# The first two pairs of output rows computed block by block without Strassen, and three token tiles loaded in quarters

## The diff under test

Pairs 0 and 1 of the first layer are taken out of the Strassen loop. Each is computed as four output blocks, 16 matmuls a block (`std`), 64 a pair: blocks 11 and 21 need the tokens of tiles 0 to 3 alone and are placed among the transposes of tiles 4 to 6; blocks 12 and 22 follow the transposes of tile 7. ScalarE copies each block to a staging buffer, and `std_store` stores both pairs. The Strassen loop begins with pair 2. The weights of pairs 0 and 1 are now loaded behind X tiles 3 and 5. Tiles 0, 1 and 7 are loaded in four transfers of 512 features each, with a semaphore each, and the four statistics instructions of such a tile wait for one quarter each. Tile 1 is normalised by ScalarE instead of VectorE, tile 3 by VectorE in two halves instead of GpSimd, and the copies out of PSUM are shared out anew between VectorE and ScalarE.

```diff
@@ -112,6 +115,7 @@
     c_xl = [ctr(f"xl{i}") for i in range(NT)]
+    c_xq = {(j, q): ctr(f"xq{j}{q}") for j in (0, 1, 7) for q in range(4)}
     c_k = [ctr(f"k{i}") for i in range(2)]
...
@@ -177,10 +181,17 @@
-        tk_x = {}
+        tk_x, tk_xq = {}, {}
         tk_norm = {}
...
         def load_x(j):
+            if (j, 0) in c_xq:
+                for q in range(4):
+                    tk_xq[(j, q)] = sp.do(
+                        lambda e, q=q: e.dma_start(xt(j)[:, q * 512:(q + 1) * 512],
+                                                   dram["X"][j * 128:(j + 1) * 128, q * 512:(q + 1) * 512]),
+                        c_xq[(j, q)], 16)
+                return
             tk_x[j] = sp.do(lambda e: e.dma_start(xt(j), dram["X"][j * 128:(j + 1) * 128, :]),
...
@@ -221,7 +232,7 @@
             toks = [None, None]
-            for a in ((1, 0) if g == 0 else (0, 1)):
+            for a in (0, 1):
                 sp.need(*[gran[x] for x in range(g0 + a * gn // 2, g0 + (a + 1) * gn // 2)])
...
@@ -305,17 +316,22 @@
             load_x(j)
+            if j in (3, 5) and next_w[0] < NS:
+                load_ready(-1, 1 + next_w[0])
         load_ready(-1, 4)
...
         TRB = {(0, 0): 0, (0, 1): 1, (1, 0): 2, (1, 1): 3, (2, 0): 4, (2, 1): 5, (3, 0): 6, (3, 1): 7,
-               (4, 1): 0, (5, 1): 1, (7, 1): 2, (4, 0): 3, (6, 1): 4, (5, 0): 5, (6, 0): 6, (7, 0): 7}
+               (4, 1): 4, (4, 0): 5, (5, 1): 6, (5, 0): 7, (6, 1): 4, (6, 0): 5, (7, 1): 6, (7, 0): 7}
         evac_of = {}
+        def x_toks(j):
+            return [tk_x[j]] if j in tk_x else [tk_xq[(j, q)] for q in range(4)]
...
             sbase = j * 32
-            dve.need(tk_x[j])
             for q in range(4):
+                dve.need(tk_xq[(j, q)] if (j, q) in tk_xq else tk_x[j])
                 t = dve.do(lambda e, q=q: e.bn_stats(sST[:, sbase + q * 6:sbase + q * 6 + 6],
...
@@ -345,8 +361,8 @@
             sbase = j * 32
-            for q in (1, 0):
-                dve.need(tk_rstd[j], tk_x[j], tk_tr[j - 4])
+            for q in ((0, 1) if j < 4 else (1, 0)):
+                dve.need(tk_rstd[j], *x_toks(j), tk_tr.get(j - 4))
                 tk_norm[j] = dve.do(lambda e, q=q: e.tensor_scalar(
...
@@ -447,77 +463,117 @@
             evac_tr(j, q, line)
+        tk_std, tk_open = {}, {}
+        def std(g, blk, order=(0, 1)):
+            i, j = int(blk[0]) - 1, int(blk[1]) - 1
+            bank = 2 * g + i
+            pe.need(bank_tok.get(bank))
+            pe.need(tk_wr[g][i])
+            for b in order:
+                pe.need(*[evac_of[(4 * j + t, b)] for t in range(4)])
+                rhs = xn[f"{b + 1}{j + 1}"]
+                for k in range(8):
+                    st0, last = b == order[0] and k == 0, b == order[1] and k == 7
+                    def mm(e, k=k, st0=st0, last=last, rhs=rhs, c0=raw_at[g] + (2 * i + b) * 1024 + k * 128):
+                        return e.matmul(ps[bank][:], sW[:, c0:c0 + 128], rhs[:, k * TH:(k + 1) * TH],
+                                        start=st0, stop=last, skip_group_check=True)
+                    tk = pe.do(mm, c_pe if last else None)
+            tk_std[(g, blk)] = tk
+        def std_out(g, blk, place):
+            bank = 2 * g + int(blk[0]) - 1
+            s, q = place
+            act.need(tk_std[(g, blk)])
+            bank_tok[bank] = tk_open[(g, blk)] = act.do(
+                lambda e: e.activation(stg(s, q), ps[bank][:], AF.Copy, bias=0.0, scale=1.0), c_act)
         S(0)
         R(0)
         S(1)
+        negmean_dve(1)
+        N(0)
         R(1)
-        N(0)
+        N_act(1)
         transposes(0)
         S(2)
         negmean_dve(2)
-        N(1)
         transposes(1)
-        E(0, 0)
-        E(0, 1)
         R(2)
         N_act(2)
         transposes(2)
         S(3)
-        E(1, 0)
         R(3)
-        norm(3, pool, c_pool)
+        E(0, 0, dve)
+        E(0, 1, dve)
+        E(1, 0, dve)
         E(1, 1)
         E(2, 0)
+        E(2, 1)
+        norm_halves(3)
+        transposes(3)
+        E(3, 0, dve)
+        E(3, 1, dve)
+        std(0, "11")
         S(4)
         negmean_dve(4)
         R(4)
         N_act(4)
-        transposes(4)
         S(5)
         negmean_dve(5)
         R(5)
+        std_out(0, "11", (2, 0))
         N_act(5)
+        std(0, "21")
+        transposes(4)
+        std(1, "11")
+        transposes(5)
         S(6)
         negmean_dve(6)
+        E(4, 1)
         R(6)
+        std_out(0, "21", (2, 2))
+        E(4, 0, dve)
         N_act(6)
-        E(2, 1, dve)
-        transposes(3)
-        transposes(5)
         S(7)
-        E(3, 0, dve)
+        E(5, 1)
         R(7)
-        E(4, 1)
-        E(5, 1)
+        std(1, "21")
+        transposes(6)
+        E(5, 0, dve)
         norm_halves(7)
-        w_sum(0, 2)
-        transposes(6)
+        transposes(7)
+        std_out(1, "11", (2, 1))
         E(6, 1)
-        transposes(7, (1,))
-        E(7, 1)
+        E(6, 0)
+        E(7, 1, dve)
+        E(7, 0, dve)
+        std_out(1, "21", (2, 3))
+        std(0, "12", (1, 0))
+        std_out(0, "12", (0, 2))
+        std(0, "22", (1, 0))
+        std_out(0, "22", (0, 0))
+        std(1, "12")
+        std_out(1, "12", (0, 3))
+        std(1, "22")
+        std_out(1, "22", (0, 1))
         gran[8] = gran[9] = tk_norm[6]
         gran[10] = gran[11] = tk_norm[7]
-        load_ready(-1, 5)
-        w_sum(0, 5)
-        w_sum(1, 2)
-        w_sum(1, 5)
-        for t in range(4):
-            tile_form(1, t)
-        w_sum(0, 1)
-        E(3, 1)
-        E(4, 0)
-        E(5, 0)
+        for g in range(NS):
+            gran[2 * g] = gran[2 * g + 1] = tk_std[(g, "22")]
+        load_ready(-1, 6)
         for si in range(3):
             form[(si, 2)], form_tok[(si, 2)] = xn["11"], [evac_of[(3, 0)]]
             form[(si, 5)], form_tok[(si, 5)] = xn["22"], [tk_evac["22"][-1]]
-        product((0, 2), 0, 2, 1, 0, [bank_tok[1], *tk_evac["11"]])
-        transposes(7, (0,))
-        E(6, 0, dve)
-        E(7, 0, dve)
-        product((0, 5), 0, 5, 0, 0, [bank_tok[0]])
-        product((1, 2), 0, 2, 4, 1, [bank_tok[4]])
-        product((1, 5), 0, 5, 3, 1, [bank_tok[3]])
-        pe.need(*[bank_tok[x] for x in (2, 5, 6, 7)])
+        for t in range(4):
+            tile_form(1, t)
+        w_sum(NS, 5)
+        w_sum(NS, 2)
+        w_sum(NS, 1)
         for t in range(4):
             tile_form(3, t)
...
@@ -525,9 +581,10 @@
         def late_forms():
+            done = [tk_std[(g, "22")] for g in range(NS)]
             f_sum(0, 6, xn["12"], xn["12"], xn["11"], False, F16, 2, 4096,
-                  [form_tok[(0, 3)][-1], tk_evac["12"][-1]])
-            f_sum(0, 7, xn["21"], xn["21"], xn["22"], False, F16, 2, 4096, [form_tok[(0, 4)][-1]])
+                  [form_tok[(0, 3)][-1], *tk_evac["12"], *done])
+            f_sum(0, 7, xn["21"], xn["21"], xn["22"], False, F16, 2, 4096, [form_tok[(0, 4)][-1], *done])
             for si in (1, 2):
...
@@ -636,6 +693,17 @@
                 lambda e: e.dma_start(stg(g % 3).rearrange("p (b t) -> p b t", b=4), s), c_zl[g % 3], 16)
+        def std_store():
+            d = dram["X1S"][:, :].rearrange("p (b k t) -> p b k t", b=4, k=16)
+            for s, blks, sel in ((2, ("11", "21"), slice(0, 4, 3)), (0, ("22", "12"), slice(1, 3))):
+                pool.need(*[tk_open[(g, b)] for b in blks for g in range(NS)])
+                for g in range(NS):
+                    tk_store[s - 3 if s else 0] = pool.do(
+                        lambda e, s=s, g=g, sel=sel: e.dma_start(
+                            d[:, sel, g, :], stg(s).rearrange("p (b g t) -> p b g t", b=2, g=2)[:, :, g, :]),
+                        c_st[s], 16)
...
@@ -679,12 +747,11 @@
             a, b, c = banks(g)
-            if g > 1:
-                product((g, 5), si, 5, a, g, [tk_c22.get(g - 2)])
-                product((g, 2), si, 2, b, g, [tk_c11.get(g - 2), tk_s2.get(g - 2)])
+            product((g, 5), si, 5, a, g, [tk_c22.get(g - 2), bank_tok.get(a)])
+            product((g, 2), si, 2, b, g, [tk_c11.get(g - 2), tk_s2.get(g - 2), bank_tok.get(b)])
             if between is not None:
                 phase_c(between)
-            product((g, 1), si, 1, c, g, [tk_e.get(g - 2)])
+            product((g, 1), si, 1, c, g, [tk_e.get(g - 2), bank_tok.get(c)])
             n = FM[si]["nk"] * 128
...
@@ -709,7 +776,9 @@
-        for g in range(NG):
+        std_store()
+        early_forms()
+        for g in range(NS, NG):
             si, p = pairs[g]
...
@@ -736,23 +805,21 @@
                 phase_a(g)
-                if g > 0:
+                if g > NS:
                     phase_c(g - 1)
                 snap_b(g)
-                if 0 < g < NG - 1:
+                if g < NG - 1:
                     w_sum(g + 1, 5)
...
                 make_d(g)
-                if g == 0:
-                    early_forms()
                 if g + 1 < NG:
...
                 w_sum(g, 7)
-                if g == 0:
```

(10 more changed lines are left out.)

## The program it belongs to

```
xn = layernorm(x)                       # x: 8192 tokens x 2048
xz = xn @ W_in.T                        # W_in: 8192 x 2048
x1, z = split(xz)                       # 4096 each
x1 = x1 @ conv_w.T                      # 4096 x 4096
attn = (x1 * D * silu(z)) @ W_out.T     # W_out: 2048 x 4096
h = relu(xn @ W1.T + b1)                # W1: 4096 x 2048
h = relu(h @ W2.T + b2)                 # W2: 4096 x 4096
ffn = h @ W3.T + b3                     # W3: 2048 x 4096
out = x + attn + ffn
```

## Baseline

| | before |
|---|---|
| time, median of 3 runs | 1794.38 us |
| profiled execution, its own time | 1794.6 us |
| span of its slowest core (1) | 1793.0 us |
| spans of the eight cores | 1790.0 to 1793.0 us |
| TensorE busy | 1760.9 us (98%) |
| VectorE busy | 875.1 us (49%) |
| ScalarE busy | 241.5 us (13%) |
| GpSimd busy | 156.9 us (9%) |
| chain that ended last | TensorE 97%, DMA 1%, VectorE 1% |

### Profiler output for the unedited kernel

How to read it: one execution, slowest core, us unless ns; L and a number is a source line. 1 busy time by engine, 2 the same in 40 slices (tenths; PEclk the granted TensorE clock), 3 DMA queues, 4 the chain that set the end, 5 groups by cost and what they waited for, 6 DMA issues and landing times.

```text
span 1793.0 us, 24710 instructions; the slowest of 8 cores (1790.0 to 1793.0 us)
## 1 busy us (share of the span) xinstructions
PE 1760.9 (98%) x9984; PEld 976.1 (54%) x9984; DVE 875.1 (49%) x1108; ACT 241.5 (13%) x374; POOL 156.9 (9%) x175
## 2 busy tenths in 40 slices
PE   3999999999999999999999999999999999999999
PEld 2444444444444444444444444444444888888888
DVE  7744444444444674444444753333333643266443
ACT  5111122222222200000000011111111100000000
POOL 1000000000000000000000000000000111122221
PEclk9999999999999999999999999999999999999999
DMA  9355545544448533333444922333335766897553
GB/s 292 121 152 165 154 143 161 165 143 151 141 132 258 180 134 128 119 113 134 141 141 147 299 81 98 115 118 117 118 105 182 250 142 134 197 260 145 115 113 55
DMA packets 64624, 271.70 MB, mean 152 GB/s; under 512 B 6528, under 2 KB 24448, under 8 KB 49024
## 3 DMA queue, kind: packets, MB, share of 16 engines
q1 hardware_dynamic: 31552, 169.88, 30.5%
q0 software_dynamic: 32416, 91.76, 19.2%
q10 hardware_dynamic: 544, 8.47, 1.6%
HBM read 211.37 MB, written 67.11 MB: 155 GB/s over the span
## 4 chain that ended last, share of the span: by engine, by line
PE 97%; DMA 1%; DVE 1%; issue 0%; ACT 0%; SPq 0%; DVEq 0%; ACTq 0%
PE ps L299 75%; PE ps L868 21%; DVE sST L319 1%; DMA sW<-WO 1%; DMA sF<-X 1%; ACT sM L375 0%; ACT sF L416 0%; PE ps L396 0%; DVE sW L246 0%; DVE sST L322 0%; DVE sF L413 0%; DVE sM L979 0%; DVE sM L341 0%; SPq L184 0%; DVEq L73 0%
## 5 line engine op out<-in xcount | busy, mean ns | idle before, releaser
L299 PE MATMUL ps<-sF,sW 128*128 128x512 bf16 (+1 forms) x6272 | 1356.3, 379 | 0.8 <-ACT sF L416 0.6
L299 PEld LDWEIGHTS ps<-sF,sW 128*128 128x128 f16 x6272 | 613.7, 98 | 741.9 <-issue 4.0
L246 DVE TENSOR_TENSOR sW<-sW 128x1024 f16<-128x1024 f16 (+1 forms) x480 | 440.5, 949 | 166.1 <-DMA sW<-W 123.9
L868 PE MATMUL ps<-sW,sF 128*128 128x256 f16 x3584 | 391.9, 273 | 0.4 <-DVE sW L246 0.3
L868 PEld LDWEIGHTS ps<-sW,sF 128*128 128x128 bf16 x3584 | 350.6, 98 | 41.9 <-issue 0.9
L562 DVE TENSOR_TENSOR sM<-ps,sM 128x512 f32<-128x512 f32 x80 | 55.2, 690 | 331.0 <-ACT sM L557 331.0
L618 DVE TENSOR_TENSOR sM<-ps,sM 128x512 f32<-128x512 f32 (+1 forms) x160 | 109.9, 688 | 119.0 <-PE ps L299 118.8
L557 ACT ACTIVATE sM<-ps 128x512 f32<-128x512 f32 x80 | 47.8, 597 | 601.8 <-PE ps L299 578.2
L246 DVE TENSOR_TENSOR sF<-sF 128x2048 bf16<-128x2048 bf16 (+2 forms) x94 | 104.2, 1170 | 2.0 <-DMA sF<-H2S 1.3
L911 POOL DMA_DIRECT2D OUT<-sM x62 | 74.2, 1238 | 294.1 <-DVE sM L962 119.9
L599 ACT ACTIVATE sM<-sM,sCN 128x512 bf16<-128x512 f32 x64 | 46.1, 722 | 243.4 <-DVE sM L618 243.3
(11 more groups left out here) (35 smaller groups left out, 215.9 us busy)
## 6 DMA issues: line engine op xcount, KB each, us to landing
sW<-W SPq DMA_DIRECT2D x48, 1024.0 KB, 9.7
sW<-WC SPq DMA_DIRECT2D x32, 1024.0 KB, 7.5
sW<-WX SPq DMA_DIRECT2D x32, 512.0 KB, 6.8
sW<-WZ SPq DMA_DIRECT2D x32, 512.0 KB, 6.0
sW<-W SPq DMA_DIRECT2D x32, 512.0 KB, 5.8
sW<-WO SPq DMA_DIRECT2D x16, 1024.0 KB, 8.7
OUT<-sM POOLq DMA_DIRECT2D x62, 256.0 KB, 5.3
X1S<-sM POOLq DMA_DIRECT2D x16, 512.0 KB, 7.5
```

Source lines behind the costliest of these rows:

```text
L246: return line.do(lambda e: e.tensor_tensor(out, a, b, ALU.subtract if sub else ALU.add), c)
L299: return e.matmul(ps[bank][:], sW[:, c0 + k * 128:c0 + (k + 1) * 128], rhs[:, k * TH:(k + 1) * TH], start=st0, stop=last, skip_group_check ...
L868: return e.matmul(ps[bank][:, lo:lo + CW], lhs[:, k * TH + tp * 128:k * TH + (tp + 1) * 128], w[:, k * CW:(k + 1) * CW], start=start, stop ...
```

## Measured

The edit hardly moved the run time (-0.24%).

The changed kernel takes 1791.11 us (median of 14 runs) beside 1794.82 us for the kernel before in the same runs. The ratio is 0.9976, 95% interval [0.9967, 0.9985], which is 4.3 us less.

What follows compares the result with a forecast made beforehand. TensorE was taken to bound the kernel. Pairs 0 and 1 were to end at 28 + 3.57 + 120 x 0.217 + 5 + 1.5 = 64.1 us instead of 67.8, 3.7 us less: 1790.7 us, range 1787 to 1795.

Steps and rivals of the forecast that it cites:

- The first block at about 28 us: Kernel start: tile 3 lands near 19.5 us, and its processing lets the first block start at about 28 us, 13 us earlier.
- The end of pairs 0 and 1 before, put at 67.8 us: Kernel before: the 112 matmuls of pairs 0 and 1 end at 40.86 + 3.57 + 0.80 + 104 x 0.217 = 67.8 us.
- 16 more matmuls for 3.5 us: Pairs 0 and 1 on TensorE: 128 matmuls instead of 112, an added 16 x 0.217 = 3.5 us.
- 64 transposes among the matmuls, about 5 us: TensorE's start: 64 transposes, before mostly ahead of the first product, now lie among the matmuls and add about 5 us.
- Waits of 1 to 2 us for the copies of tile 7, with the late landing of tiles 6 and 7 hidden behind TensorE's work: After four blocks: 1 to 2 us allowed for tile 7's copies; tiles 6 and 7 land some 6 us later, hidden.
- the 38 us of the forecast: Loads at the start: X tiles 6 and 7 land near 38 us, some 6 us later, behind 2 MB of weights.
- The low clock, alike in both: TensorE's first eight matmuls: 3.57 us at a granted clock of 0.50, in both kernels.
- the way on which the change would lose: First block at 31 us, tile 7 3 us later, waits, clock at 0.50 for a stretch: 1797 us; chance of slower 0.12.
- The rest unchanged: Everything after pair 1: the work is the same in both kernels.
- 64.1 us for this point: Changed kernel: pairs 0 and 1 end at 28 + 3.57 + 120 x 0.217 + 5 + 1.5 = 64.1 us.

## Review

### Why the prediction was right, and where its parts were off

The forecast was 1790.7 us, and the kernel takes 1791.1 us. By the ratio that is 4.3 us less than before (0.9976, [0.9967, 0.9985]), where 3.7 us were forecast.

The main cause of the gain is the one that was forecast: TensorE computes the output blocks of pairs 0 and 1 that need only tiles 0 to 3 from 28.0 us on (median core), where it stood before its first product until 39.6 us. Of this head start of 11.6 us 3.8 us are left a few pairs later: 3.5 us go into 16 more matmuls, some 3.5 us into transposes that now lie behind the first block, and the remaining 0.8 us is left for waits and low clock. The gain holds only together with the early weights. The same blocks with the weights behind all tiles made the kernel 3.8 us slower than before (1798.7 us); the early weights without the blocks made it 5.4 us slower (1801.0 us).

- **The first block at about 28 us.** Right: 27.3 to 28.9 us. The sum from tile 3's landing through statistics, normalising, transposes and copies held.
- **The end of pairs 0 and 1 before, put at 67.8 us.** The sum is 0.4 us too long by its own rows: the last 104 of the 112 matmuls start at 44.87 us and so end at 67.4. Without this the forecast gain is 3.3 us.
- **16 more matmuls for 3.5 us.** Right in kind: the stream runs at 0.216 us a matmul after as before.
- **64 transposes among the matmuls, about 5 us.** Somewhat too much. On the slowest core the four groups take 0.89, 0.89, 1.05 and 1.22 us, 4.1 us in all.
- **Waits of 1 to 2 us for the copies of tile 7, with the late landing of tiles 6 and 7 hidden behind TensorE's work.** The size held on most cores: six wait 1.4 to 2.0 us in all, core 7 under 0.5 us, and the slowest core 3.0 us (from 43.53, the end of sixteen matmuls of 0.216 us that began at 40.07, to 44.80 us, then 1.37 and 0.33 us). The reason did not: the landing is not hidden. VectorE begins tile 6's statistics at 38.0 us on the median core, near the 38 us of the forecast, but the statistics and the normalising still follow, and TensorE is through with its work before both tiles have gone through them. With 1 MB of weights less ahead of tiles 6 and 7 (pair 1 computing with pair 0's weights) these statistics begin at 35.0 us and the waits before the transposes of tiles 6 and 7 are at most 0.3 us.
- **The quartered loads.** The forecast left them out of its sum, without a reason. With the three tiles loaded whole and all else kept, tile 6's statistics begin at 35.2 us, six cores wait at most 0.3 us before the transposes of tiles 6 and 7, and the kernel takes 1789.0 us, ratio 0.9966 [0.9950, 0.9982]. The snapshot of pair 4, a ScalarE copy that marks the same place of the stream in all kernels, puts the cost of the quarters at 2.3 us (87.2 against 84.9 us on the median core); put alone into the kernel before they cost 2.6 us by the same mark (93.6 against 91.0 us). In the time of the whole kernel neither difference is clear of the intervals.
- **The low clock, alike in both.** Off in size, in both directions. In the kernel before, only three cores ran their first eight matmuls in 3.57 us; four took 1.89 us, full speed. In the changed kernel the first 32 matmuls took 7.57 us up to the next transposes on the slowest core, against 6.92 at full speed, so 0.65 us were lost where the sum had about 1.8. But cores 2 and 3 were granted half the clock a second time after the waits for tiles 6 and 7, and lost 1.7 us there (15.66 against 13.97 us for 64 matmuls). The forecast had named such a fall only as part of the way on which the change would lose. Core 2 is the slowest core of the profiled execution because of it, and this execution, 1792.4 us, is the longest of the nine that the ratio counts (1789.1 to 1792.4 us).
- **The rest unchanged.** Right within 0.5 us: from the snapshot of pair 4 to the end the median core takes 1700.7 us after and 1700.2 us before.

The whole start of the slowest core closes. From 27.26 us to the end of the last block at 64.43 us are 37.2 us: 128 x 0.2164 = 27.7 of matmuls, 4.1 of transposes, 3.0 of waits and 2.4 of low clock. The forecast had 64.1 us for this point, and that it came so near on this core is luck: the waits were under-estimated by 1.5 us and the second fall of the clock, 1.7 us, was not in the sum, while the start was over-estimated by 0.7, the transposes by 0.9 and the first low clock by 1.2. On the median core the last block ends near 62.8 us.

One part of the change was never run apart from the rest: the new sharing of the work on the tiles. In the kernel before, GpSimd normalises tile 3, on core 0 so:

```profile
24.38 7.23 POOL L341 TENSOR_SCALAR sM<-sF,sST 128x2048 bf16<-128x2048 f32 x1 [23.68 <-ACT sST L331]
```

Over the eight cores this ends at 30.9 to 32.8 us, and transposes and a copy follow. An estimate from these rows is that with the old sharing the first block could not start before 33 to 35 us. So of the head start of 11.6 us some 5 to 7 us also rest on the new sharing. The early weights are shown to be needed by a run that differs in nothing else. The run without the blocks had the old sharing too, but in it VectorE stood idle for 2.8 to 3.9 us until tile 6 landed, and no sharing shortens that. What the sharing is worth alone in the kernel before is not shown.

The Trainium skill, "DMA: Bandwidth & Descriptors", section "Bandwidth", advises batches of 1 MiB or more for three quarters of the peak rate; its figures are of loads issued from GpSimd. The traces agree in direction for loads that SyncE issues, in the first 12 us: with 1 MB tiles the cores load at 269 to 288 GB/s from 5 to 12 us, with tiles 0 and 1 in pieces of 256 KB, whose rows are 2 KB instead of 8 KB, at 218 to 248 GB/s. Half of the 0.7 MB by which the quartered loads fall behind is lost in the first 5 us, with the DMA engines 35 to 46% busy against 43 to 59%; from 12 to 35 us there is no difference. Whether the number of transfers, their start or the length of the rows does it was not taken apart.

What stays open: why only two of eight cores fell to the low clock after nearly the same pauses. Core 3 fell after a single pause of 1.29 us before tile 7's transposes and one of 0.33 us behind them; cores 0, 5 and 6 had 1.36 and 0.33 us there and did not fall. The Trainium skill, "TensorE: Matmul & The Clock Gate", section "What's actually happening", says that the number of matmuls that a kernel runs at the low clock varies from run to run. The trace shows such a spread over the cores of one execution: the 32 matmuls of the first two blocks take from 7.07 to 8.75 us. With ten matmuls without a use in the pauses no core fell, but that is one profiled execution, and the kernel did not get faster.

### What to carry to other kernels

Where the first products need all of an input that is still landing, look for a form of the work that needs only what has landed, even one with more operations: 16 extra matmuls (3.5 us) bought a start 11.6 us earlier on the median core. Such a form and the order of the loads must be changed together, since each alone made the kernel slower. Splitting a load to start on it earlier can pay only where the engine behind it is waiting and the loads behind it have time to spare. Here it cost 0.7 MB of loading in the first 12 us and delayed everything behind it. And compare medians over the cores: the slowest core of one kernel beside that of the other would have shown a start 13.6 us earlier (40.86 and 27.26 us).

### What the runs showed of the hardware

- With two 1 MB tiles loaded in pieces of 128 x 512 f32 (2 KB rows, 256 KB each) the cores moved 166 to 170 GB/s over the first 12 us (mean of the eight cores, five kernels), with whole tiles 223 to 227 GB/s (three kernels). From 5 to 12 us the DMA engines were 89 to 96% busy with the pieces (changed kernel) and 95 to 98% with whole tiles (the same kernel with these).
- TensorE was granted 0.52 of its clock, the 1.2 GHz level, from 49 to 52 us on core 2, after pauses of 1.12, 1.36 and 0.33 us around its last two groups of transposes, and 0.51 on core 3, after pauses of 1.29 and 0.33 us; cores 0, 5 and 6, with pauses of 1.36 and 0.33 us, stayed at 2.4 GHz.
- Normalising a tile (128 x 2048, f32 to bf16) took 7.23 us on GpSimd (kernel before) and 1.53 us on VectorE in two halves (changed kernel).
